# Padded small projections, a reordered opening and four banks of exponentials in a state-space and ternary feed-forward kernel

### What is the reference?

```python
def _L0_xattn_ref(hidden_states, z, in_proj_w, conv_w, conv_b, x_proj_w, dt_proj_w, dt_proj_b, A_log, D):
    x = jnp.einsum('bld,ed->bel', hidden_states, in_proj_w)
    xc = jax.lax.conv_general_dilated(x, conv_w, ...)       # 4 taps, depthwise
    x = silu(xc + conv_b[None, :, None])                    # u, [4, 512, 512]
    x_dbl = jnp.einsum('bdl,ed->bel', x, x_proj_w)          # 16 + 16 + 16 rows
    dt_low, Bm, Cm = jnp.split(x_dbl, [dt_rank, dt_rank + d_state], axis=1)
    dt = softplus(jnp.einsum('brl,dr->bdl', dt_low, dt_proj_w) + dt_proj_b[None, :, None])
    A = -jnp.exp(A_log)
    def step(state, inp):
        d, b, c, u = inp
        state = state * jnp.exp(d[..., None] * A) + (d * u)[..., None] * b[:, None, :]
        return state, jnp.einsum('bdn,bn->bd', state, c)
    ...
    y = (y + D[None, :, None] * x) * silu(z)
def _weight_quant(w):
    scale = 1.0 / jnp.clip(jnp.mean(jnp.abs(w)), EPS)
    return jnp.round(jnp.clip(w * scale, -1.0, 1.0)) / scale
x = x + jnp.tanh(g_xattn[0]) * _L0_xattn_ref(ctx_1024, _layernorm(x, axis=-1), ...)
x = x + jnp.tanh(g_ffn[0]) * _L0_ffn_ref(_layernorm(x, axis=-1), ...)   # _bitlinear: gate, up, down
```

### Which lines change?

It has five parts. The weights of the two small projections are padded with zeros to 128 columns and 128 rows. TensorE takes the last four input projections and two step-size projections earlier; the sums and roundings of the gate weights stand between taps on VectorE, which takes all four sums. The first two units read u where it was made, and GpSimd multiplies for unit 0 before the statistics of z. The loads of B are interleaved with the stores of u. In units 0 to 3 four banks hold exponentials, ScalarE being up to three states ahead.

```diff
-        w_xp_sb = sb("w_xp_sb", [P, NT, NPROJ])
+        w_xp_sb = sb("w_xp_sb", [P, NT, P])
...
-        p_mean = (pY[:, 2 * P:], pG[1][:, :], pG[0][:, :])
+        p_mean = (pY[:, 2 * P:], pT[:, :], pT[:, :])
...
             if s < PLAIN:
-                return pA[:, n % 2, :]
+                return (pA[:, 0, :], pA[:, 1, :], pG[0][:, :], pG[1][:, :])[n % 4]
...
             def store_u(b):
+                first = NT * b if b else len(u_in)
                 sp.wait_ge(S["k_u"], NT * b + NT)
-                sp.dma_start(u_rows[NT * b:NT * b + NT].rearrange("s p l -> p s l"), u_all[:, NT * b:NT * b + NT, :]).then_inc(S["c_ust"], 16)
+                sp.dma_start(u_rows[first:NT * b + NT].rearrange("s p l -> p s l"), u_all[:, first:NT * b + NT, :]).then_inc(S["c_ust"], 16)
...
             store_u(2)
+            store_bc(2)
             sp.wait_ge(S["k_p3"], NW)
             sp.wait_ge(S["c_bst0"], 16)
-            load_b(0)
-            store_bc(2)
+            load_b(0, (0,))
             store_u(3)
+            load_b(0, (1,))
             sp.wait_ge(S["k_conv"], UNITS)
             load_z(0)
             load_z(1)
             load_x(0)
+            load_b(0, (2, 3))
+            store_bc(3)
             load_x(1)
-            store_bc(3)
...
-            load_u(0)
             load_c(0)
-            load_u(1)
...
-                    mm = pe.matmul(pT[0:NPROJ, :], w_xp_sb[:, k, :], u_all[:, b * NT + k, :], start=(k == 0), stop=(k == NT - 1))
+                    mm = pe.matmul(pT[:, :], w_xp_sb[:, k, :], u_all[:, b * NT + k, :], start=(k == 0), stop=(k == NT - 1))
...
-                pe.matmul(pv[i % 6], w_dt_sb[0:RANK + 1, t * P:(t + 1) * P], rows[b][0:RANK + 1, :], start=True, stop=True).then_inc(S["k_v"], 1)
+                pe.matmul(pv[i % 6], w_dt_sb[:, t * P:(t + 1) * P], rows[b], start=True, stop=True).then_inc(S["k_v"], 1)
...
             project(11)
+            dt_proj(0)
+            dt_proj(1)
             x_proj(1)
+            project(12)
+            project(13)
             rows_transpose(1)
             w_total(0)
+            project(14)
+            project(15)
             x_proj(2)
-            for t in range(NT):
-                project(3 * NT + t)
-            for i in range(6):
+            rows_transpose(2)
+            for i in range(2, 6):
                 dt_proj(i)
             x_proj(3)
-            rows_transpose(2)
-            for i in range(6, UNITS):
+            for i in range(6, 3 * NT):
                 dt_proj(i)
             rows_transpose(3)
+            for i in range(3 * NT, UNITS):
+                dt_proj(i)
...
+            dt_u(0)
+            gp.wait_ge(S["k_px"], UNITS)
+            times_b(0, 0)
+            times_b(0, 1)
             gp.wait_ge(S["k_st"], 2 * UNITS)
...
-            for c in range(NDB):
-                times_b(0, c)
+            times_b(0, 2)
+            times_b(0, 3)
...
-                act.activation(rows[b][0:NPROJ, :], pT[0:NPROJ, :], ACT.Identity, bias=one_row[0:NPROJ, :]).then_inc(S["k_rows"], 1)
+                act.activation(rows[b], pT[:, :], ACT.Identity, bias=one_row[:, :]).then_inc(S["k_rows"], 1)
...
-            act.wait_ge(S["c_g0"], 16)
-            w_abs(0, NW - 1)
...
-                past(act, S["s_scan"], g - 1 if g < PLAIN * NS + 2 else g - 2)
+                past(act, S["s_scan"], g - 3 if g < PLAIN * NS + 2 else g - 2)
...
-            exponential(0)
+            for g in range(3):
+                exponential(g)
             for s in range(PLAIN):
                 for n in range(NS):
-                    exponential(s * NS + n + 1)
+                    if s * NS + n + 3 < PLAIN * NS + 2:
+                        exponential(s * NS + n + 3)
...
-            for i in range(0, 2 * NT, 2):
-                taps(i)
+            taps(0)
+            taps(2)
+            taps(4)
             dve.wait_ge(S["k_a"], 1)
             dve.tensor_scalar(a_neg[:, :, :], a_raw[:, :, :], -1.0, None, ALU.mult)
             w_abs(0, 0)
+            taps(6)
             w_abs(0, 1)
             taps(8)
+            rows_copy(0)
+            w_abs(0, 2)
             taps(10)
-            w_abs(0, 2)
-            rows_copy(0)
+            w_abs(0, 3)
             w_means(0)
-
-            for c in range(NW):
-                dve.wait_ge(S["k_wm"], 3)
-                dve.tensor_scalar(raw(0, c), raw(0, c), w_inv[:, 0:1], MAGIC, ALU.mult, ALU.add).then_inc(S["k_p1"], 1)
-                if c == 1:
-                    taps(12)
+            w_round(0)
+            w_round(1)
+            taps(12)
+            rows_copy(1)
+            w_round(2)
             taps(14)
-            rows_copy(1)
+            w_round(3)
+            rows_copy(2)
             for i in range(UNITS):
                 x_stats(i)
...
-            rows_copy(2)
-            for c in range(NW):
-                w_abs(1, c)
+            w_abs(1, 0)
+            w_abs(1, 1)
             rows_copy(3)
+            w_abs(1, 2)
+            w_abs(1, 3)
```

More of the change, by code:

```diff
@@ L66 @@
 ROOT_F = F ** 0.5
-SEMAPHORES = """c_a c_small c_ctx0 c_ctx1 c_ctx2 c_ctx3 c_x c_w c_bst0 c_bst1 c_bst2 c_bst3 c_ust c_g0 c_g1 c_g2
+SEMAPHORES = """c_a c_in c_small c_ctx0 c_ctx1 c_ctx2 c_ctx3 c_x c_w c_bst0 c_bst1 c_bst2 c_bst3 c_ust c_g0 c_g1 c_g2
     k_const k_acc k_lag2 k_tap k_conv k_u k_px k_xp k_rows k_tr k_xdT k_v k_dt k_st k_zs k_a
@@ L254, in load_x, with load_b @@
                              x[b, :, t * P:(t + 1) * P].rearrange("(t p) c -> p t c", p=P)).then_inc(S[f"d_xr{j}"], 16)
-            def load_b(b):
-                for q in range(4):
+            def load_b(b, quarters=range(4)):
+                for q in quarters:
                     past(sp, S["s_dbu"], (b * NT - 1) * NCH + 2 * q + 2)
@@ L268, in _ @@
             load_ctx(0)
-            sp.dma_start(w_in_sb, w_in.rearrange("(k p) e -> p k e", p=P)).then_inc(S["c_small"], 16)
+            sp.dma_start(w_in_sb, w_in.rearrange("(k p) e -> p k e", p=P)).then_inc(S["c_in"], 16)
             sp.dma_start(w_cv[:, :, :], w_conv).then_inc(S["c_small"], 16)
@@ L274, in _ @@
             load_ctx(2)
-            sp.wait_ge(S["k_const"], 1)
+            sp.wait_ge(S["k_const"], 2)
             sp.dma_start(w_xp_sb[:, :, 0:RANK], w_xp[:, 0:RANK].rearrange("(t p) n -> p t n", p=P)).then_inc(S["c_w"], 16)
@@ L345, in w_total @@
             def w_total(m):
-                pe.wait_ge(S["k_abv"], NW - 1 if m == 0 else 2 * NW - 1)
-                pe.wait_ge(S["k_abs"], NW + 1 if m == 2 else 1)
+                pe.wait_ge(S["k_abs" if m == 2 else "k_abv"], 2 * NW if m == 1 else NW)
                 pe.matmul(p_mean[m][:, 0:NW], ones[:, :], w_sum[:, NW * m:NW * m + NW], start=True, stop=True).then_inc(S["k_ws"], 1)
@@ L369, in dt_proj @@
                 past(pe, S["k_dt"], i - 5)
-                pe.matmul(pv[i % 6], w_dt_sb[0:RANK + 1, t * P:(t + 1) * P], rows[b][0:RANK + 1, :], start=True, stop=True).then_inc(S["k_v"], 1)
-            pe.wait_ge(S["c_small"], 48)
+                pe.matmul(pv[i % 6], w_dt_sb[:, t * P:(t + 1) * P], rows[b], start=True, stop=True).then_inc(S["k_v"], 1)
+            pe.wait_ge(S["c_in"], 16)
             for i in range(2 * NT):
                 project(i)
-            pe.wait_ge(S["k_const"], 7)
+            pe.wait_ge(S["k_const"], 8)
             pe.wait_ge(S["c_w"], 7 * 16)
@@ L433, in z_transpose @@
                 past(pe, S["f_o"], s - NT - 1)
+                if s in (0, 3):
+                    pe.wait_ge(S["k_wm"], 7 if s else 4)
                 for k in range(NT):
@@ L506, in _ @@
                         w_total(1)
-                    if s == 2 and n == 10:
+                    if s == 2 and n == 12:
+                        pe.wait_ge(S["s_szT"], s + 1)
                         w_total(2)
@@ L602, in _ @@
             gp.memset(w_xp_sb[:, :, :], 0.0).then_inc(S["k_const"], 1)
+            gp.memset(w_dt_sb, 0.0).then_inc(S["k_const"], 1)
             gp.memset(ident[:, :], 0.0).then_inc(S["k_const"], 1)
@@ L606, in _ @@
             gp.memset(ones[:, :], 1.0).then_inc(S["k_const"], 1)
-            gp.wait_ge(S["k_const"], 5)
+            gp.wait_ge(S["k_const"], 6)
             gp.affine_select(out=ident[:, :], in_=ident[:, :], compare_op=ALU.not_equal, fill=1.0, base=0,
@@ L612, in _ @@
             gp.memset(neg_half[:, :], -0.5).then_inc(S["k_const"], 1)
-            gp.wait_ge(S["k_const"], 8)
+            gp.wait_ge(S["k_const"], 9)
             for i in range(UNITS):
@@ L618, in _ @@
                 gp.tensor_tensor(xc[i % 4][:, 1:L], xc[i % 4][:, 1:L], xb[i % 4][:, 1:L], ALU.add).then_inc(S["k_conv"], 1)
[L620 to L627, removed]
             def residual(s):
@@ L647, in dt_u @@
             def dt_u(s):
-                gp.wait_ge(S[f"d_u{s % 2}"], (s // 2) * 16 + 16)
+                past(gp, S[f"d_u{s % 2}"], (s // 2) * 16)
                 past(gp, S["s_dbu"], s * NCH - NCH)
@@ L668, in _ @@
             gp.wait_ge(S["k_px"], UNITS)
-            for c in range(NDB):
```

(44 more changed lines are left out.)

### What did one profiled run look like?

How to read it: one execution, slowest core, us unless ns; L and a number is a source line. 1 busy time by engine, 2 the same in 40 slices (tenths; PEclk the granted TensorE clock), 3 DMA queues, 4 the chain that set the end, 5 groups by cost and what they waited for, 6 DMA issues and landing times. The chain is left out here.

```text
span 692.5 us, 9025 instructions
## 1 busy us (share of the span) xinstructions
PE 534.3 (77%) x2966; PEld 357.3 (52%) x2966; DVE 571.0 (82%) x780; ACT 510.9 (74%) x711; POOL 514.7 (74%) x296
## 2 busy tenths in 40 slices
PE   6987957666466868787878787878787878797996
PEld 2332336556365555555555565555555555654453
DVE  2849659989979898989898989898989898985552
ACT  4849378877796768787878687777778787767774
POOL 2423298889988989898989898989999898921100
PEclk9986558798976979999999899999999999899999
DMA  8991910251371010014520010055100000000001
GB/s 307 400 372 68 367 58 1 74 201 46 136 274 45 1 45 2 31 31 178 199 81 30 32 31 31 32 211 192 55 31 32 30 31 17 0 16 16 17 16 46
DMA packets 30529, 65.52 MB, mean 95 GB/s; under 512 B 3713, under 2 KB 11905, under 8 KB 27410
## 3 DMA queue, kind: packets, MB, share of 16 engines
q1 hardware_dynamic: 30482, 64.94, 26.1%
HBM read 56.28 MB, written 8.65 MB: 94 GB/s over the span
## 5 line engine op out<-in xcount | busy, mean ns | idle before, releaser
L664 POOL TENSOR_TENSOR area_s<-area_s,b_bc 128x1024 f32<-128x1024 f32 x128 | 300.5, 2360 | 34.6 <-DVE u_all L1122 27.8
L410 PE MATMUL pY<-ident,area_s 128*128 128x128 f32 x640 | 109.8, 301 | 124.3 <-DVE area_s L1130 124.2
L857 ACT ACTIVATE pA<-dt_all,a_neg 128x512 f32<-128x512 f32 x192 | 129.8, 684 | 51.5 <-DVE area_s L1122 32.0
L410 PEld LDWEIGHTS pY<-ident,area_s 128*128 128x128 f32 x640 | 77.0, 151 | 160.6 <-DVE area_s L1130 111.4
L1122 DVE TENSOR_TENSOR_SCAN area_s<-pA,area_s 128x512 f32<-128x512 f32 x112 | 134.5, 1211 | 21.2 <-ACT pA L857 21.2
L447 PE MATMUL pG<-wq_gu,area_f 128*128 128x512 fp8e4 x448 | 105.0, 379 | 3.3 <-ACT area_f L823 3.3
L656 POOL TENSOR_TENSOR u_all<-u_all 128x1024 f32<-128x1024 f32 x44 | 103.7, 2357 | 0.0
L1130 DVE TENSOR_TENSOR area_s<-area_s,pC 128x512 f32<-128x512 f32 x144 | 95.2, 662 | 3.9 <-DVE area_s L1122 2.9
L404 PE MATMUL pC<-ident,xdT 128*128 128x128 f32 x576 | 95.6, 296 | 0.7 <-ACT dt_all L752 0.7
L1122 DVE TENSOR_TENSOR_SCAN u_all<-pA,area_s 128x512 f32<-128x512 f32 x64 | 77.2, 1213 | 1.6 <-ACT pA L857 1.6
L404 PEld LDWEIGHTS pC<-ident,xdT 128*128 128x128 f32 x576 | 75.8, 151 | 4.5 <-ACT dt_all L752 2.3
(11 more groups left out here) (152 smaller groups left out, 916.3 us busy)
## 6 DMA issues: line engine op xcount, KB each, us to landing
b_bc<-bc_rows SPq DMA_DIRECT2D x16, 1024.0 KB, 8.2
area_s<-x SPq DMA_DIRECT2D x32, 256.0 KB, 2.9
u_all<-bc_rows SPq DMA_DIRECT2D x14, 512.0 KB, 5.6
b_bc<-w_gate SPq DMA_DIRECT2D x1, 4096.0 KB, 14.0
dt_all<-x SPq DMA_DIRECT2D x1, 4096.0 KB, 24.3
area_f<-w_up SPq DMA_DIRECT2D x1, 4096.0 KB, 33.7
u_rows<-u_all SPq DMA_DIRECT2D x4, 1024.0 KB, 16.1
u_all<-u_rows SPq DMA_DIRECT2D x16, 256.0 KB, 3.1
```

Source lines behind the costliest of these rows:

```text
L410: mm = pe.matmul(pY[:, k * P:(k + 1) * P], src[:, k * P:(k + 1) * P], ident[:, :], is_transpose=True, start=(first and k == 0), stop=(last ...
L664: gp.tensor_tensor(db[c % NDB], du[s % 2].rearrange("p (a l) -> p a l", a=1).to_broadcast([P, CH, L]), b_bc[:, CH * c:CH * c + CH, :], ALU ...
L857: act.activation(exp_bank(s, n), dt_all[:, s, :], ACT.Exp, scale=a_neg[:, s % NT, n:n + 1]).then_inc(S["s_exp"], 1)
```

### How long did it take before?

| | |
|---|---|
| time, median of 3 runs | 691.01 us (689.68 to 694.68) |
| the profiled execution | 694.32 us, span 692.5 us |
| VectorE busy | 571.0 us (82%) |
| TensorE busy | 534.3 us (77%) |
| GpSimd busy | 514.7 us (74%) |
| ScalarE busy | 510.9 us (74%) |
| first scan starts | 92.09 us |

### What happened to the run time?

New time over old: 0.9669, so faster.

The changed kernel takes 668.35 us (median of 4 runs, 668.09 to 671.32) against 691.75 us before (median of 4 runs, one more than in the table above, 689.68 to 694.68): a ratio of 0.9669, 95% interval 0.9623 to 0.9714, faster by 3.3%.

The account below looks back on a forecast made before the run. Everything before the first scan was taken as lost whole, with VectorE, no longer TensorE, last there after the change. 691 - 16 (opening) - 6 (four units after it) = 669 us, 8 times in 10 between 660 and 680.

Parts of the forecast that it names:

- The first scan at 75 to 76 us, 16 us gained: Opening: the first scan, at 92.09 us before, would start at 75 to 76 us, gaining 16 us.
- 52 + 22 = 74 us: Opening: 52 us, then VectorE's work after the last tap: 9.58 us statistics, 8.86 absolute sums, about 4 copies, rounding, aggregation.
- The last projections 8 us earlier by the order: Opening: bringing the last four projections ahead gains 8 us, after the extra absolute sum that VectorE takes over.
- Padding keeps TensorE's higher clock, worth 10 us: Opening: small projections padded to 128 rows and columns hold the higher clock; twelve or so at about half the time, 10 us.
- The reload falls away: Opening: GpSimd's 10.00 us idle for the reload of u disappears; no separate gain was given.
- VectorE is last: Opening: VectorE, no longer TensorE, is the last to finish before the first scan at 75 to 76 us.
- Four banks are worth 6 us, since GpSimd is busy 106.27 of 119 us: Four units after the opening: ScalarE three ahead saves 6 of VectorE's 12.5 us wait for exponentials, GpSimd being so busy.
- Later units unchanged: Units after the first four: no change in time, 0 us in the sum.

### Why was the prediction right, and where its terms were off?

The forecast of 669 us (660 to 680) met 668.35 us. The change works through two things of about the same size: the opening before the first scan lost waits, 15.96 us in the traces, and the four units after it lost theirs, 12.06 us in the traces. The largest single part is the second, the four banks of exponentials: with two banks again and all else as changed, the kernel took 679.39 us, 10.5 us more than the changed kernel by the ratios to the kernel before (3.9 us either way, an estimate from the two intervals).

- **The first scan at 75 to 76 us, 16 us gained.** Right: it moved from 92.09 to 76.13 us. Three parts were undone one at a time. The first scan came 4.9 us later without the padding, 6.7 with u stored and reloaded for the first two units, and 5.7 with the old order of the opening. Together that is 17.3 us, more than the 15.96 us gained, so the gains do not simply add: each depends on the others being there. In time they cost 4.4, 6.9 and 2.8 us, each with some 3.8 us either way, so that only the reload's is well clear of noise. The prediction's own sum was 52 + 22 = 74 us, with 1 to 2 us more that it did not account for; measured were 53.10 us, 21.63 us of VectorE's work behind the last taps (the adds of the convolution) and a wait of 1.40 us.
- **The last projections 8 us earlier by the order.** Right in size: the last taps end at 53.10 us instead of 60.67, 7.6 us earlier. Of these the order gave 6.4 us: with the order of before put back, and the padding kept, they ended at 59.50 us, and VectorE waited 5.57 us ahead of the taps again.
- **Padding keeps TensorE's higher clock, worth 10 us.** The mechanism was right. With padding the granted clock was 1.00 from 60 to 72 us; without it, in the same new order and with TensorE busy without a break, it was 0.78 there and 0.50 in the 8 us that followed (7.31 of them busy). Granted clocks of 1.00 and 0.50 are 2.4 and 1.2 GHz, and 0.78 is the mean of a stretch that had both. The Trainium skill, in "TensorE: Matmul & The Clock Gate", Part 1, says that the clock follows how busy TensorE has been recently and that activity releases the throttle; by that alone the unbroken run of narrow projections should have kept 2.4 GHz, and this case's trace differs. The size depends on what stands beside it: on the kernel before, padding alone brought the last Softplus 10.06 us forward; in the new order it was 6.7 us, since six narrow (17-row) projections right after a 64-column one still ran fast.
- **The reload falls away.** Right, and more than a remark. Padding alone, with the reload in place, moved the first scan only to 89.07 us, behind a product that waited 10.02 us for the reload, and the time by nothing that can be measured (ratio 0.9986, 0.9960 to 1.0011). With the reload put back into the changed kernel, and GpSimd's first products behind the statistics of z again, VectorE idled 8.43 us ahead of the first scan and the time was 676.47 us.
- **VectorE is last.** This step failed, by 1.4 us. VectorE was done first, at 74.73 us. ScalarE waited 1.98 us for GpSimd's statistics of z, which the change puts behind two products, before it loaded the table for the first exponential.
- **Four banks are worth 6 us, since GpSimd is busy 106.27 of 119 us.** This term was mis-sized: it was 11.3 us in the traces with only the banks put back to two (119.58 us with two, 108.30 with four) and 10.5 us in time. The waits of VectorE, then of GpSimd, in the kernel before, from 92 to 211 us (total us, times, longest):

```profile
DVE area_s L1122 <- ACT pA L857: 12.5, 12, 2.8
DVE u_all L1122 <- ACT pA L857: 1.6, 3, 0.7
```

```profile
POOL area_s L664 <- DVE area_s L1122: 5.2, 5, 1.8
POOL area_s L664 <- DVE u_all L1122: 4.7, 4, 1.8
```

  VectorE waited for exponentials in both of its rows, 14.1 us and not 12.5. GpSimd's busy time did not call for the cut to 6 us either: 119 less 106.27 leaves 12.73 us, about all of the wait, so the half was a judgement without a row. And 9.9 us of GpSimd's idle time were waits for scans, which came sooner once the exponentials did. With four banks VectorE waits 0.9 us for exponentials and GpSimd 4.0 us for scans; the four units, 108.30 us, are only 2.5 us longer than VectorE's own 105.83 us of work. GpSimd's work is the same with two banks (104.46 us) and with four (103.97 us).
- **Later units unchanged.** Nearly: they took 1.78 us more in the trace of the changed kernel, and between 0.51 us less and 1.42 us more in those of the five variants measured beside it.

That the total came within 1 us of the forecast is in part luck. The term of the banks was some 5 us too small, and the forecast gain of 22 us still met 23.4: in the traces it was 16 + 12 - 1.8 = 26.2 us, less the 2.6 us by which the profiled execution of before was above its median and 0.3 us by which that of the changed kernel was below its own (to rounding).

### What carries over to other kernels?

Find every thing that must be there before a long stage can start, with the time at which each is ready: a cure for one moves the start only up to the next, and padding that brought the last Softplus 10 us forward was worth nothing that could be measured while a reload held another engine. An engine that is 90% busy beside one that waits is no floor until one knows what its idle tenth waits for; if it is the same chain, a deeper buffer returns that too. For a small projection it pays to try the whole array: with the same 512 columns streamed it cost TensorE nothing more (four records took 1.88 us with 17 rows and with 128, both at the higher clock), and here only the padded ones kept that clock.

### What did the hardware show that I had not expected?

- TensorE without a gap is not always at its higher clock. In the kernel before it was busy for 6.00 of the 6 us from 78 to 84 us with 17-row projections, at a granted clock of 0.50. With nothing changed but the padding, the last eight projections, now of 128 rows, kept it busy for 7.41 of the 8 us from 72 to 80 us, at 1.00. In the new order without the padding it was 7.31 of the 8 us from 72 to 80 us, at 0.50. Right after a 64-column projection the 17-row ones still ran at full speed (1.88 us for four records, then 3.61). Both paddings, of the columns of one projection and of the rows of the other, were always made together, so their shares are open.
- The end of the kernel, after the y product of unit 15 (szT<-pY,szT, the last of VectorE's sixteen), is the same code in all kernels. It took 72.2 us in the kernel before, the changed one and the one with the old order, and 74.7 to 75.1 us in the other four (padding undone, two banks, reload put back, padding alone). In the windows of the longer ones TensorE runs part of it at the lower clock: with padding alone 0.79 from 56 to 72 us into the end (0.97 before), and in the other three 0.64 or 0.65 from 8 to 16 us into the end, where the changed kernel has 1.00. Without padding, those 8 us:

```profile
604.70:612.70 8.00, 7.31 (x23) 2.79 (x23) 1.71 (x3) 4.24 (x7) 0.23 (x1) 0.64 0.00 0
```

  A step of nearly 3 us can so come or go at the end, whatever a change did at the beginning. The costs in time of the padding, the reload and the two banks (4.4, 6.9 and 10.5 us) may each hold up to 2.7 us of it, since the trace of the changed kernel has the short end and theirs the long one; the moves of the first scan and the stretch of units 0 to 3 do not. That this is why padding alone, 3.0 us ahead at the first scan, was not faster is argued from one profile, and not shown.
